# Quarter-array mixing products, the last scaling and sum on other engines, and a turned task order

## The edit

- The mixing products take only the 64 rows of `vT` and `mixT` that belong to one side (the even or the odd heads), so that each uses a quarter of the array: 64 rows by 64 columns. The two sides of different sequences alternate. For this the channels of q, k and v are ordered by side, and `mixT` is half as wide.
- The last scaling is done by ScalarE into a new buffer `ffn_s`; the last sum by GpSimd.
- The softmax weight (1+t)/(1-t) is computed as 2/(1-t) - 1, and `above_s` goes away.
- Waits that are implied by others are taken out, on all engines.
- The task lists are put in another order, and `LAST_LAG` becomes 9.

```diff
@@ tables @@
-    t[:, T_BLOCK:T_BLOCK + QUADS] = c[:, None] // 32 == np.arange(QUADS)[None, :]
+    t[:, T_BLOCK:T_BLOCK + QUADS] = c[:, None] // 32 % QUADS == np.arange(QUADS)[None, :]
@@ buffers @@
-QUADS = 128 // 32
+QUADS = 64 // 32
-        mixT = sb("mixT", [128, 2, NB, 128])
+        mixT = sb("mixT", [128, 2, NB, 64])
+        ffn_s = sb("ffn_s", [128, 2, NT, D])
+        def by_side(w):
+            return w.rearrange("k (h s d) -> k s h d", s=2, d=DH)
@@ SyncE @@
-                for task, lag in ((load_x, 0), (load_res, 4), (turn_hq, 7), (load_ctx, 0), (store, 8)):
+                for task, lag in ((load_res, 3), (load_x, 0), (turn_hq, 7), (load_ctx, 0), (store, 9)):
@@ GpSimd @@
+            pool.wait_ge(s_wqkvo, 64)
+            pool.tensor_copy(wv_side[:, :].rearrange("k (s h d) -> k s h d", s=2, d=DH), by_side(wv_s)).then_inc(s_wv_side, 1)
+            def finish(c):
+                pool.wait_ge(s_ffn, c.number + 1)
+                if c.has(2):
+                    pool.wait_ge(out_stored[c.slot], 16 * c.turn)
+                pool.tensor_tensor(res[:, c.slot], ffn_s[:, c.slot], x2[:, c.number % X2_RING], ALU.add).then_inc(s_out, 1)
-                for task, lag in ((hit_pairs, 3), (round_x, 5), (roll_sum, 3), (quant_x, 5), (near_heads, 3),
-                                  (quant_h, 7), (spread, 3), (variances, 0), (roots, 0), (norm2, 4), (prob, 2),
-                                  (hit, 2)):
+                for task, lag in ((quant_h, 7), (round_x, 5), (roll_sum, 3), (quant_x, 5), (near_heads, 3),
+                                  (variances, 0), (roots, 0), (spread, 3), (norm2, 4), (finish, 8), (prob, 2),
+                                  (hit, 2), (hit_pairs, 2)):
@@ VectorE @@
-                vec.tensor_scalar(above_s[:, c.slot], half_tanh[:, c.slot], 1.0, None, ALU.add)
-                vec.tensor_tensor(grow_s[:, c.slot].rearrange("p b i -> p (b i)"), above_s[:, c.slot], inv_below_s[:, c.slot],
-                                  ALU.mult).then_inc(s_grow, 1)
+                vec.tensor_scalar(grow_s[:, c.slot].rearrange("p b i -> p (b i)"), inv_below_s[:, c.slot], 2.0, -1.0,
+                                  ALU.mult, ALU.add).then_inc(s_grow, 1)
-            def finish(c):
-                for t in range(NT):
-                    last = vec.scalar_tensor_tensor(res[:, c.slot, t], bank67[:, 1, t * D:(t + 1) * D], out_unit[:, c.slot, t:t + 1],
-                                                    x2[:, c.number % X2_RING, t], ALU.mult, ALU.add)
-                last.then_inc(s_out, 1)
-                for task, lag in ((drop, 3), (moments1, 1), (lags, 3), (below, 3), (peak2, 7), (inv_below, 3),
-                                  (shift, 3), (grow, 3), (unit2, 7), (same, 3), (total, 3), (scale2, 7),
-                                  (inv_total, 3), (conv_left_4, 6), (peak1, 5), (conv_left_5, 6), (unit1, 5),
-                                  (scale1, 5), (conv_right_5, 6), (conv_right_4, 6), (spectrum, 2), (stats1, 0),
-                                  (finish, 8), (residual, 4), (turn_near, 3), (stats2, 4), (largest, 2), (moments2, 4)):
+                for task, lag in ((moments2, 5), (drop, 3), (moments1, 1), (lags, 3), (below, 3), (turn_near, 4),
+                                  (inv_below, 3), (shift, 3), (peak2, 7), (grow, 3), (same, 3), (total, 3),
+                                  (unit2, 7), (inv_total, 3), (scale2, 7), (conv_left_4, 6), (spectrum, 2),
+                                  (peak1, 5), (conv_right_4, 6), (unit1, 5), (conv_left_5, 6), (scale1, 5),
+                                  (conv_right_5, 6), (stats1, 0), (residual, 4), (stats2, 4), (largest, 2)):
@@ ScalarE @@
+            def unscale(c):
+                act.wait_ge(s_out_unit, c.number + 1)
+                act.wait_ge(s_out_ps, c.number + 1)
+                for t in range(NT):
+                    last = sc.activation(ffn_s[:, c.slot, t], bank67[:, 1, t * D:(t + 1) * D], ACT.Copy, scale=out_unit[:, c.slot, t:t + 1])
+                last.then_inc(s_ffn, 1)
-                for task, lag in ((silu_product, 5), (v, 1), (silu, 5), (xc, 0), (xq_T, 4), (tanh_drop, 1), (q_k, 0),
-                                  (middle_tap_4, 4), (middle_tap_5, 4), (round_h, 5), (q_spectrum, 0), (mixed, 2)):
+                for task, lag in ((middle_tap_4, 5), (q_spectrum, 1), (round_h, 6), (middle_tap_5, 5), (mixed, 3),
+                                  (v, 1), (unscale, 7), (xc, 0), (silu, 5), (silu_product, 5), (tanh_drop, 1),
+                                  (xq_T, 4), (q_k, 0)):
@@ TensorE @@
-                        last = mm(bank01[:, 1, at:at + 128], xcT[:, c.slot, n, t * 128:(t + 1) * 128], w[:, :], start=True, stop=True)
+                        last = mm(bank01[:, 1, at:at + 128], xcT[:, c.slot, n, t * 128:(t + 1) * 128], by_side(w), start=True, stop=True)
-                mm(bank2[:, 0:TOK], wv_s[:, :], xcT[:, c.slot, 1], start=True, stop=True).then_inc(s_v_ps, 1)
+                mm(bank2[:, 0:TOK], wv_side[:, :], xcT[:, c.slot, 1], start=True, stop=True).then_inc(s_v_ps, 1)
                 pe.wait_ge(s_mixT, c.number + 1)
-                if c.has(1):
-                    pe.wait_ge(s_x2, c.number)
                 for b in range(NB):
-                    at = slice(b * L, (b + 1) * L)
-                    by_side = mixT[:, c.slot, b].rearrange("p (h s d) -> p s d h", s=2, d=DH)
                     for side in range(2):
-                        last = mm(bank3[side * L:(side + 1) * L, at], vT[:, c.slot, at], by_side[:, side], start=True, stop=True)
+                        of = (b + 2 * side) % NB
+                        rows = slice(side * L, (side + 1) * L)
+                        last = mm(bank3[rows, of * L:(of + 1) * L], vT[rows, c.slot, of * L:(of + 1) * L],
+                                  mixT[rows, c.slot, of].rearrange("p (h d) -> p d h", d=DH), start=True, stop=True)
@@ h_T @@
-                pe.wait_ge(s_silu, c.number + 1)
                 pe.wait_ge(s_silu_p, c.number + 1)
-                if c.has(1):
-                    pe.wait_ge(s_hr, c.number)
-                if c.has(OUT_BEHIND + 1):
-                    pe.wait_ge(s_out, c.number - OUT_BEHIND)
@@ output @@
                 if c.has(1):
-                    pe.wait_ge(s_out, c.number)
+                    pe.wait_ge(s_ffn, c.number)
@@ TensorE's list @@
-                for task, lag in ((xc_T, 0), (corr, 1), (xq_T, 4), (h_T, 5), (q_and_k, 0), (hidden_4, 4),
-                                  (hidden_5, 4), (hidden_conv, 4), (dft, 0), (mixed, 2), (values, 0), (output, 6),
-                                  (project, 2)):
+                for task, lag in ((mixed, 3), (values, 1), (output, 7), (xc_T, 0), (project, 3), (corr, 1),
+                                  (q_and_k, 0), (xq_T, 4), (h_T, 5), (hidden_4, 4), (dft, 0), (hidden_5, 4),
+                                  (hidden_conv, 4)):
```

More of the change, by code:

```diff
@@ L53 @@
 NEAR = 32 // DH
-QUADS = 128 // 32
+QUADS = 64 // 32
 T_FQ, T_FK, T_G, T_ID, T_NEAR, T_BLOCK, T_ROLL = 0, 128, 256, 320, 448, 452, 456
 T_COLS = T_ROLL + DH
-LAST_LAG = 8
+LAST_LAG = 9
 def tables():
@@ L175, in build @@
         neg_half = sb("neg_half", [128, 2 * NT])
-        wq_mid = sb("wq_mid", [128, 128])
+        wq_mid, wv_side = sb("wq_mid", [128, 128]), sb("wv_side", [128, 128])
         x_in, ctx_in = sb("x_in", [128, 2, NT, D]), sb("ctx_in", [128, 2, NT, D])
@@ L196, in build @@
         drop_s, half_tanh = sb("drop_s", [128, 2, NB * TOP]), sb("half_tanh", [128, 2, NB * TOP])
-        above_s, below_s = sb("above_s", [128, 2, NB * TOP]), sb("below_s", [128, 2, NB * TOP])
+        below_s = sb("below_s", [128, 2, NB * TOP])
         inv_below_s, grow_s = sb("inv_below_s", [128, 2, NB * TOP]), sb("grow_s", [128, 2, NB, TOP])
@@ L233, in build @@
             sem(n) for n in ("s_wr", "s_wc", "s_wq", "s_wtap", "s_w1T_ps", "s_w2T_ps", "s_wtapT_ps", "s_weights"))
-        (s_st1, s_mv1, s_var, s_rstd, s_wq_mean, s_wq_mid, s_xcT_ps, s_xcT, s_qk_ps, s_v_ps, s_qk, s_v, s_dft,
+        (s_st1, s_mv1, s_var, s_rstd, s_wq_mean, s_wq_mid, s_wv_side, s_xcT_ps, s_xcT, s_qk_ps, s_v_ps, s_qk, s_v, s_dft,
          s_q_spec, s_spec, s_corr, s_top_v, s_top_i, s_shift, s_drop, s_same, s_tanh) = (sem(n) for n in (
-             "s_st1", "s_mv1", "s_var", "s_rstd", "s_wq_mean", "s_wq_mid", "s_xcT_ps", "s_xcT", "s_qk_ps", "s_v_ps",
+             "s_st1", "s_mv1", "s_var", "s_rstd", "s_wq_mean", "s_wq_mid", "s_wv_side", "s_xcT_ps", "s_xcT", "s_qk_ps", "s_v_ps",
              "s_qk", "s_v", "s_dft", "s_q_spec", "s_spec", "s_corr", "s_top_v", "s_top_i", "s_shift",
@@ L249, in build @@
         (s_hid4, s_hid5, s_hid_conv, s_tap4, s_left4, s_conv4, s_tap5, s_left5, s_conv5, s_silu, s_silu_p,
-         s_hT, s_am2, s_unit2, s_scale2, s_out_unit, s_hr, s_hq, s_out_ps, s_out) = (sem(n) for n in (
+         s_hT, s_am2, s_unit2, s_scale2, s_out_unit, s_hr, s_hq, s_out_ps, s_ffn, s_out) = (sem(n) for n in (
```

(41 more changed lines are left out.)

64 lines of the change are left out of this document (removed).

## The program it belongs to

```python
Q, K, V = heads(layernorm(x) @ wq), heads(ctx @ wk), heads(ctx @ wv)   # (B, 16, 8, L)
corr = irfft(rfft(Q) * conj(rfft(K)), n=L)
top_vals, top_idx = top_k(corr, 4)
w = softmax(top_vals)
out = sum(w[..., i] * roll_channels_in_head(V, top_idx[..., i] % 8) for i in range(4))
x = x + out @ wo
# feed-forward: act_quant to 8 bits, weight_quant to -1, 0, 1
h = bit_linear(layernorm(x), w1)                # 128 -> 512
h = silu(depthwise_conv1d(h, conv_w, conv_b))   # 3 taps along the tokens
x = x + bit_linear(h, w2)                       # 512 -> 128
```

## Baseline

| | before |
|---|---|
| median of 3 runs | 198.54 us (198.37 to 200.18) |
| the profiled execution, its own time | 197.93 us |
| its span in the profile | 196.1 us |
| TensorE matmul busy | 164.9 us (84%) |
| VectorE busy | 162.8 us (83%) |
| GpSimd busy | 121.7 us (62%) |
| ScalarE busy | 117.6 us (60%) |
| granted TensorE clock | 0.972 of full speed |

### Profiler output for the unedited kernel

How to read it: one execution, slowest core, us unless ns; L and a number is a source line. 1 busy time by engine, 2 the same in 40 slices (tenths; PEclk the granted TensorE clock), 3 DMA queues, 4 the chain that set the end, 5 groups by cost and what they waited for, 6 DMA issues and landing times. The chain is left out here.

```text
span 196.1 us, 4653 instructions
## 1 busy us (share of the span) xinstructions
PE 164.9 (84%) x1294; PEld 139.3 (71%) x1294; DVE 162.8 (83%) x770; ACT 117.6 (60%) x258; POOL 121.7 (62%) x272
## 2 busy tenths in 40 slices
PE   0679677998999999999999999999999957847312
PEld 0559467877887979797979797979798756646211
DVE  1567778697999999999999999999999989855621
ACT  0331444468677686868686868686868557464420
POOL 3010556885696868686878787878777786650220
PEclk9999999999999999999999999999999999988975
DMA  5800132011034243364324242415040409303312
GB/s 161 210 0 19 36 84 80 28 57 55 2 29 108 31 131 57 107 31 134 80 87 98 65 108 57 119 44 131 6 113 2 107 0 112 80 0 80 76 44 67
DMA packets 36777, 13.91 MB, mean 71 GB/s; under 512 B 19088, under 2 KB 36624, under 8 KB 36752
## 3 DMA queue, kind: packets, MB, share of 16 engines
q1 hardware_dynamic: 36752, 13.62, 30.3%
HBM read 7.32 MB, written 2.10 MB: 48 GB/s over the span
## 5 line engine op out<-in xcount | busy, mean ns | idle before, releaser
L725 ACT ACTIVATE y<-bank,conv_bias,taps 128x256 f32<-128x256 f32 x48 | 25.4, 563 | 17.2 <-PE bank L901 10.9
L760 ACT ACTIVATE hr<-bank,round_s,scale_s 128x512 f32<-128x512 f32 x32 | 23.0, 773 | 3.0 <-DVE scale_s L652 3.0
L419 POOL TENSOR_SCALAR hq<-hr 128x1024 bf16<-128x1024 f32 x16 | 16.7, 1047 | 11.7 <-ACT hr L760 11.7
L886 PE MATMUL bank<-xqT,w1T 128*128 128x256 f32 x96 | 23.9, 385 | 0.0
L643 DVE TENSOR_REDUCE am<-bank 128x2 f32<-128x1024 f32 x16 | 19.5, 1219 | 4.7 <-PE bank L913 4.7
L901 PE MATMUL bank<-xqT,w1T_tap 128*128 128x256 f32 x96 | 23.3, 378 | 0.0
L839 PE MATMUL bank<-qk,tab 64*128 64x256 f32 x128 | 19.1, 419 | 4.0 <-ACT qk L694 4.0
L616 DVE SCALAR_TENSOR_TENSOR y<-bank,taps,y 128x252 f32<-128x252 f32 x48 | 21.0, 465 | 1.4 <-ACT y L725 1.1
L924 PE MATMUL bank<-w2T,hqT 128*128 128x128 bf16 x128 | 10.4, 227 | 12.4 <-issue 8.3
L901 PEld LDWEIGHTS bank<-xqT,w1T_tap 128*128 128x128 f32 x96 | 18.1, 189 | 2.6
L623 DVE SCALAR_TENSOR_TENSOR y<-bank,taps,y 128x252 f32<-128x252 f32 x48 | 19.8, 467 | 0.0
(11 more groups left out here) (94 smaller groups left out, 419.7 us busy)
## 6 DMA issues: line engine op xcount, KB each, us to landing
x_in<-in_x SPq DMA_DIRECT2D x16, 128.0 KB, 2.5
ctx_in<-in_ctx SPq DMA_DIRECT2D x16, 128.0 KB, 2.6
x_res<-in_x SPq DMA_DIRECT2D x16, 128.0 KB, 2.6
result<-res SPq DMA_DIRECT2D x16, 128.0 KB, 2.2
w_in<-in_L_ffn_w SPq DMA_DIRECT2D x2, 256.0 KB, 3.6
hqT<-hq SPq DMA_TRANSPOSE x16, 2.8
tab<-in_table SPq DMA_DIRECT2D x1, 232.0 KB, 3.3
wq_s<-in_L_xattn_wq SPq DMA_DIRECT2D x1, 64.0 KB, 3.2
```

What stands on the lines that cost most here:

```text
L725: last = sc.activation(y[:, c.slot, j], hid_tile(j), ACT.Identity, bias=conv_bias[:, j:j + 1], scale=taps[:, j, 1:2])
L760: last = sc.activation(hr[:, c.slot, t], bank67[:, t], ACT.Identity, bias=round_s[:, 0:1], scale=scale2_s[:, c.slot, t:t + 1])
L886: last = mm(hid_tile(j), w1T[:, j], xqT[:, c.slot, :, 1:L + 1], start=True, stop=True)
```

## Expected

TensorE and VectorE, both full, were taken to bound the 9.52 us step, TensorE shrinking less. Saving 0.5 to 0.6 us over 15 to 16 steps gives 8 us, less 0.7: 198.5 - 7.5 = 191.0 us, range 186.5 to 196.0.

## Timing with the edit

Slower: a run takes 3.8% more time than it did.

| | before | after |
|---|---|---|
| median | 198.49 us (198.37 to 200.18, 4 runs) | 205.93 us (205.75 to 206.08, 4 runs) |
| ratio of after to before | | 1.0375 (95% interval 1.0325 to 1.0426) |
| span of the profiled execution | 196.1 us | 203.9 us |
| TensorE matmul busy | 164.9 us (84%) | 169.9 us (83%) |
| VectorE busy | 162.8 us (83%) | 158.2 us (78%) |

What follows compares the result with a forecast made beforehand.

Steps and rivals of the forecast that it cites:

- Two engines are full, and the one that shrinks less sets the gain: Steady stretch: TensorE and VectorE busy 20.00 and 19.86 of 20 us; VectorE falls to about 8.8 us a step, TensorE to 9.0.
- The mixing products go from 1.09 to 0.57 us a step: TensorE's sixteen mixing passes run at the transform's rate, two halves side by side, gaining 0.5 us a step.
- The sum also counted 15 to 16 steps of gain: Whole kernel: 15 to 16 steps at 0.5 to 0.6 us give 8 us, less 0.7 for the drain.
- Fewer waits may return 0.1 us a step: TensorE, each step: taking out waits may return another 0.1 us beyond the 0.5 us from the mixing products.
- The scaling fits on ScalarE, the sum on GpSimd: ScalarE takes 0.74 us of scaling, reaching 8.0 us a step; GpSimd's halved spreading product, 1.04 us before, pays for the sum.
- The turned order keeps the depth, and the hop over two engines costs the drain 0.7 us once: Task lists and drain: the new order leaves pipeline depth unchanged; moving the last scaling and sum adds some 0.7 us once.
- The strongest way to slower: ScalarE, 84% full, frees the output bank late; TensorE waits some 0.8 us a step before transposes, about 203 us; slower: 0.07.

## Afterwards

### Why the prediction was wrong

The prediction was 191.0 us (186.5 to 196.0). Measured were 205.93 us, against 198.49 before. The forecast gain came from one step, that the mixing products on quarters of the array would take half the time; they took no less. The loss came from two parts of the change that the prediction held to be nearly free, the new task order and the move of the last scaling and sum.

**Main cause of the loss.** The new order of the task lists is its larger part. With the quarter products and the new weight alone the kernel took 198.71 us; with the new order and the omitted waits on top, but the last scaling and sum still on VectorE, 204.79 us; with everything 205.93 us. The other way round the shares are closer: with everything but the new order and the omitted waits it took 203.22 us, so the move alone costs 4.5 us and the order on top of it 2.7. The two costs overlap in the drain, and no run separates the order from the omitted waits.

What the order does in the steady stretch is shown by the rows. TensorE is full there, and the new list puts the forward transform, which works on two halves of the array's rows, in between the hidden products of the feed-forward part, which use all rows at once. TensorE stands idle at a change of shape, 0.33 us at this one, and the three plain hidden products went from 1.20 to 1.39 us a step; with the transform put back behind them they took 1.19 us again. With the 0.05 us of the quarter products this is the whole way from 9.52 to 9.76 us, and about 2.2 us in nine steps. The rest of the loss lies at the ends of the pipeline: 1.1 us from chunk 0 to chunk 4 in the kernel after, and 4.2 us behind chunk 13 (3.6 us with the scaling and sum on VectorE). Of these, 1.7 us went with a stretch in which TensorE ran partly at 1.2 GHz; the quarter products alone had such a stretch too, so it is not shown to come from the order.

**Two engines are full, and the one that shrinks less sets the gain.** Right. VectorE lost work, and nothing came of it, since TensorE stayed full. How much VectorE loses was mis-sized: 0.75 us a step was forecast, down to 8.8; it was busy 9.47 us a step before and 9.16 after. Why it is not more stays open; it is off the path.

**The mixing products go from 1.09 to 0.57 us a step, since row halves run side by side.** This step failed, and with it the whole gain of 0.5 us a step, 8 us in the sum. They took 1.14 us, and the kernel with the quarter products and the new weight alone took 198.71 us. The transform's two row halves do overlap, but I carried that over to quarters that differ in columns too. The rows of the kernel before could have warned: there the mixing products alternated between two column halves and still took 0.85/16 = 53 ns a pass for 64 columns, a quarter of the 0.21 us that a full-array pass of 256 columns takes. On quarters, streaming 128 columns took 98 ns a pass, loading 32 columns instead of 64 still took 52, and a second bank for the second side changed nothing. The sum also counted 15 to 16 steps of gain, where only the nine from chunk 4 to chunk 13 run at the full step of 9.52 us before.

**Fewer waits may return 0.1 us a step.** Nothing came back: outside the mixing and the hidden products TensorE's segments add up to the same 7.30 us in both kernels.

**The scaling fits on ScalarE, the sum on GpSimd.** Right for the steady stretch: 2 x 0.364 us measured, 2 x 0.372 estimated; ScalarE came to 16.17/20 x 9.76 = 7.9 us a step, and 8.0 was forecast. The sum took GpSimd 0.728 us, and its spreading product fell from 1.041 to 0.614 us.

**The turned order keeps the depth, and the hop over two engines costs the drain 0.7 us once.** This step failed too. The last hop alone was 0.8 us, near the 0.7: the last scaling began at 199.87 and the sum ended at 201.29, 1.42 us, where VectorE needed 0.61. But three chunks of the drain pay as well, 2.0 us together in the old order, since the scaling stands ahead of the silu in ScalarE's order and waits for the last products. In the old order the move took the kernel from 198.71 to 203.22 us. In the new order it cost 1.1 us, because the silu there already waits for VectorE's taps. And the turned order itself, put at nothing, cost 2.7 us with the move and 6.1 without it.

**The strongest way to slower: ScalarE frees the bank late, TensorE waits 0.8 us a step, 203 us.** The time was near, and that is luck, since the mechanism was another: TensorE waits for no engine in the steady stretch, and for ScalarE only while the pipeline fills and drains. That a list of tasks can cost an engine time by where it changes the shape of the array was not among the ways I weighed.

### What to carry to other kernels

When an engine is full, write down its segments from start to start and look at the idle time between them: a reordered list can add a change of array shape, and what a change costs is visible in the rows of the kernel before (0.17 to 0.33 us of idle time at each; the one change more cost 0.19 us a step). Overlap seen for one kind of tiling is evidence for that kind alone; ask first whether the group at hand already overlaps. And a moved operation is priced twice, by its load in the steady stretch and by the tasks behind it in the in-order list when the pipeline drains: here the second price was 4.5 us in the old order and 1.1 in the new, with a load that fitted.

### What the runs showed of the hardware

- Two alternating quarter products (64 rows by 64 columns, f32) run one after the other: 55 ns a pass for 64 streamed columns and 98 ns for 128, in one bank or in two. Row halves of the transform overlap (1.06 us for eight passes of 256 columns, where 1.7 would be serial).
- A load of 32 columns and one of 64 gave the same pass, 52 and 55 ns.
- TensorE's loads stand idle 0.33 us between full-array products and row halves, either way, and ahead of the mixing products, and 0.17 to 0.19 us between the mixing products and full-array products. One change more cost 0.19 us net.
- Costs of order and of move did not add: 6.1 and 4.5 us apart, 7.2 us together, counted from 198.71 us.
